# A three-layer interaction network on TensorE: order of the first units, hidden stores and tail rearranged

## The diff under test

Seven edits. (1) B(-3) and B(-2) are emptied one step earlier than before (after the products of B(-2) and of B(-1)), B(-1) keeps its place, and A(0) is emptied one offset earlier. (2) The four first loads of shifted x are no longer issued together: the third waits for the first to have landed, the fourth for the second. (3) The x turns of chunk 0 move from (0,4), (0,14), (1,4) to (-3,3), (1,4), (2,4), their stores with them; the gathers of chunk 1 start at the second offset of step 2 instead of step 1. (4) Stores of hidden are issued by ScalarE, B's at offset 13 and A's at offset 24 of a step; SyncE keeps two quarters of B(-3) and B(-2). (5) The first loads of A(0) come in an explicit order. (6) C(64) accumulates in A's accumulators, and C(63) is emptied after the first products of C(64). (7) The transposes and copies of the sums of all but the last chunk's last two quarters, and the first layer's matmuls of the first two quarters for its first two row groups, come before the last sums are ready.

```diff
 def turn_at(c, n):
     if c == 0:
-        return [(-4, 0), (0, 4), (0, 14), (1, 4)][n]
+        return [(-4, 0), (-AHEAD, QB), (1, 4), (2, 4)][n]
...
 def fetch_at(c, f):
     if c == 1:
-        return 1 + f // 4, (4, 10, 16, 22)[f % 4]
+        return 2 + (f + 1) // 4, (4, 10, 16, 22)[(f + 1) % 4]
...
-EARLY_EVAC = {("B", -3): (-1, QB), ("B", -2): (0, QB), ("B", -1): (0, QB + 2), ("A", 0): (1, QB + 2)}
-SHARED_STORE = ("B", -AHEAD)
-EARLY_USER = {("B", -1): ("B", -3), ("B", 0): ("B", -2), ("C", 1): ("B", 0)}
-EARLY_ACC = {("B", -3): "B", ("B", -2): "C", ("B", -1): "B", ("B", 0): "C"}
+STORE_AT = {"B": 13, "A": 24}
+EARLY_EVAC = {("B", -3): (-2, QB), ("B", -2): (-1, QB), ("B", -1): (0, QB + 2), ("A", 0): (1, QB + 1),
+              ("C", BLOCKS - 1): (BLOCKS, QB + QA + 2)}
+EARLY_STORE = {("B", -3): (-2, QB), ("B", -2): (-1, QB), ("B", -1): (0, QB + 4), ("A", 0): (1, QB + 3)}
+SHARED_STORE = (("B", -3), ("B", -2))
+EARLY_USER = {("B", -1): ("B", -3), ("B", 0): ("B", -2), ("C", 1): ("B", 0), ("C", BLOCKS): ("A", BLOCKS - 1)}
+EARLY_ACC = {("B", -3): "B", ("B", -2): "C", ("B", -1): "B", ("B", 0): "C", ("C", BLOCKS): "A"}
+EARLY_COPIES = ((0, 0, CHUNKS), (1, 0, CHUNKS), (2, 0, CHUNKS - 1), (3, 0, CHUNKS - 1))
+LATE_COPIES = ((2, CHUNKS - 1, CHUNKS), (3, CHUNKS - 1, CHUNKS))
...
         # SyncE
-            for i in range(-AHEAD, 1):
-                load_shifted(i)
-            for i in range(-AHEAD, BLOCKS + 1):
-                repeat_x("A", i + 1)
-                load_pair("A", i, 4)
-                for kind, j in EARLY_EVAC:
-                    if kind == "B" and EARLY_EVAC[kind, j][0] == i:
-                        store_hidden(kind, j)
+            load_shifted(-3)
+            load_shifted(-2)
+            for q in range(QB):
+                sp.wait_ge(first_loaded[q], 16)
+            load_shifted(-1)
+            store_x(1, (0,))
+            sp.wait_ge(xs_loaded[block_of("B", -2) % AHEAD], 16)
+            load_shifted(0)
+            store_shared("B", -3)
+            store_x(1, (1,))
+            repeat_x("A", 0)
+            load_pair("A", 0, 0)
+            store_shared("B", -2)
+            for p in range(1, 4):
+                load_pair("A", 0, p)
+            load_extra("A", 0)
+            load_pair("A", 0, 4)
+            store_x(1, (2, 3))
+            for i in range(BLOCKS + 1):
+                if i:
+                    repeat_x("A", i + 1)
+                    load_pair("A", i, 4)
                 for p in range(4):
                     load_pair("C", i, p)
                     if (i, 4) in TURNS:
                         store_x(TURNS[i, 4], (p,))
-                if i >= 0:
-                    load_shifted(i + 1)
-                if ("B", i) not in EARLY_EVAC:
-                    store_hidden("B", i)
+                load_shifted(i + 1)
+                if i == 0:
+                    repeat_x("A", 1)
...
-                store_hidden("A", i)
...
         # ScalarE
+            def store_hidden(kind, i):
+
+                act.wait_ge(hidden_turned, HIDDEN[kind, i])
+                for dst, src in hidden_quarters(kind, i, range(2 if (kind, i) in SHARED_STORE else 0, 4)):
+                    act.dma_start(dst, src).then_inc(hidden_stored, 16)
...
+                    if (i, o) == (BLOCKS + 1, 0):
+                        for n, (k, c0, c1) in enumerate(EARLY_COPIES):
+                            act.wait_ge(top_t, n + 1)
+                            copy_sums(k, c0, c1)
...
+                        if exists(kind, j) and EARLY_STORE.get((kind, j), (j, STORE_AT[kind])) == (i, o):
+                            store_hidden(kind, j)
...
         # TensorE
+                    if (i, o) == (BLOCKS, max(DVE_LOW)):
+                        pe.wait_ge(pooled_done, PHASE["C", BLOCKS - 1])
+                        for k in range(4):
+                            turn_sums(k, range(CHUNKS if k < 2 else CHUNKS - 1))
+            pe.wait_ge(top_loaded, 6 * 16)
+            pe.wait_ge(top_copied, 2)
+            for m in range(2):
+                first_top(m, range(2))
             pe.wait_ge(pooled_done, len(PHASE))
...
+            for k in range(2, 4):
+                turn_sums(k, range(CHUNKS - 1, CHUNKS))
+            for m in range(2, 4):
+                first_top(m, range(2))
+            pe.wait_ge(top_copied, 6)
             for m in range(4):
-                for k in range(4):
-                    last = pe.matmul(h1_ps[m], w1t[:, k, m * P:(m + 1) * P], ht[:, k, :], start=(k == 0), stop=(k == 3))
-                last.then_inc(top_mm, 1)
+                first_top(m, range(2, 4)).then_inc(top_mm, 1)
```

More of the change, by code:

```diff
@@ L199, in build @@
         b2t = xs_flat[:, 1030:1032]
-        ht = hr_flat[0:KTOP, 0:2048].rearrange("p (k n) -> p k n", k=4)
+        ht = xb_flat[0:KTOP, 0:2048].rearrange("p (k n) -> p k n", k=4)
         h1 = zf_flat[:, 0:2048].rearrange("p (k n) -> p k n", k=4)
@@ L203, in build @@
         y_row = zf_flat[0:1, 3072:3584]
-        turn_ps = [acc["B"][:, 0, :], acc["B"][:, 1, :], acc["A"][:, 0, :], acc["A"][:, 1, :]]
+        turn_ps = [acc["B"][:, 0, :], acc["B"][:, 1, :], acc["C"][:, 0, :], acc["C"][:, 1, :]]
         zps = acc["B"][:, :, :].rearrange("p e n -> p (e n)")[:, 0:TG * COLS].rearrange("p (t c) -> p t c", t=TG)
@@ L211, in build @@
                    for k, v in x_homes.items()}
-        h1_ps = [acc["C"][:, 0, :], acc["C"][:, 1, :], xps_flat[:, 0:512], xps_flat[:, 512:1024]]
+        h1_ps = [xps_flat[:, 0:512], xps_flat[:, 512:1024], acc["A"][:, 0, :], acc["A"][:, 1, :]]
         h2_ps = [acc["B"][:, 0, :], acc["B"][:, 1, :]]
-        y_ps = acc["A"][:, 0, :]
+        y_ps = acc["C"][:, 0, :]
         ids_loaded = sem("ids_loaded")
@@ L368, in repeat_x, with store_shared @@
                              ).then_inc(xb_loaded[kind], 16)
-            def store_hidden(kind, i):
-                if not exists(kind, i):
-                    return
+            def store_shared(kind, i):
                 sp.wait_ge(hidden_turned, HIDDEN[kind, i])
-                for dst, src in hidden_quarters(kind, i, range(2 if (kind, i) == SHARED_STORE else 4)):
+                for dst, src in hidden_quarters(kind, i, range(2)):
                     sp.dma_start(dst, src).then_inc(hidden_stored, 16)
@@ L445, in _ @@
                     load_pair("A", i + 1, p)
-                    for o in (14, 16):
-                        if (i, o) in TURNS:
-                            store_x(TURNS[i, o], (p,))
-                store_hidden("A", i)
+                    if (i, 16) in TURNS:
+                        store_x(TURNS[i, 16], (p,))
                 load_extra("A", i + 1)
@@ L456, in _ @@
                         sp.dma_start(dst, src).then_inc(top_loaded, 16)
-            sp.wait_ge(z_done, N_GRANULES)
+            sp.wait_ge(x_spread, len(SPREAD))
             sp.dma_start(ht[HALF:KTOP, :, :], dense_t).then_inc(top_loaded, 16)
@@ L591, in take_hidden, with copy_sums @@
                 act.activation(taken[:, :, 0:HALF], acc[acc_of(kind, i)][:, :, 0:HALF], ACT.Relu).then_inc(hidden_taken, 1)
+            def store_hidden(kind, i):
+                act.wait_ge(hidden_turned, HIDDEN[kind, i])
+                for dst, src in hidden_quarters(kind, i, range(2 if (kind, i) in SHARED_STORE else 0, 4)):
+                    act.dma_start(dst, src).then_inc(hidden_stored, 16)
+            def copy_sums(k, c0, c1):
+                act.activation(ht[0:HALF, k, c0 * P:c1 * P], turn_ps[k][0:HALF, c0 * P:c1 * P], ACT.Copy
+                               ).then_inc(top_copied, 1)
             act.wait_ge(ones_ready, 3)
@@ L620, in _ @@
                         high_part(kind, i, q)
-            for k in range(4):
[L623 to L627, removed]
+            for n, (k, c0, c1) in enumerate(LATE_COPIES):
+                act.wait_ge(top_t, len(EARLY_COPIES) + n + 1)
+                copy_sums(k, c0, c1)
             act.wait_ge(top_loaded, 6 * 16)
@@ L840, in granule, with turn_sums, first_top @@
                 last.then_inc(pe_used, 1)
+            def turn_sums(k, chunks):
+                for c in chunks:
+                    last = pe.matmul(turn_ps[k][0:HALF, c * P:(c + 1) * P], pooled[:, c, k * HALF:(k + 1) * HALF],
+                                     ident[:, :], start=True, stop=True, is_transpose=True)
+                last.then_inc(top_t, 1)
+            def first_top(m, ks):
+                for k in ks:
+                    last = pe.matmul(h1_ps[m], w1t[:, k, m * P:(m + 1) * P], ht[:, k, :], start=(k == 0), stop=(k == 3))
+                return last
             for i in range(-AHEAD, BLOCKS + 1):
@@ L846, in _ @@
                         granule(kind, i, q)
-            pe.wait_ge(pooled_done, len(PHASE))
[L849 to L855, removed]
+                    if (i, o) == (BLOCKS, max(DVE_LOW)):
[6 more added lines that the diff above has]
+                first_top(m, range(2))
+            pe.wait_ge(pooled_done, len(PHASE))
+            for k in range(2, 4):
```

(5 more changed lines are left out.)

## What the kernel has to compute

```python
for i in range(3):
    z = jnp.einsum('bmd,bnd->bmnd', x, hidden).reshape(B, -1, D)
    cur = jax.nn.relu(jnp.einsum('bcd,co->bod', z, Ws[i]) + bs[i][None, :, None])
    if i != 2:
        hidden, direct = cur[:, :100, :], cur[:, 100:, :]
    else:
        direct = cur
    finals.append(direct)
z = jnp.sum(jnp.concatenate(finals, axis=1), axis=-1)     # 512 x 400
h = jnp.concatenate([z, dense_ctx], axis=1)               # 512 x 416
h = jnp.maximum(h @ W_top1 + b_top1, 0.0)
h = jnp.maximum(h @ W_top2 + b_top2, 0.0)
y = h @ W_top3
```

## Where the time went without the edit

| | |
|---|---|
| time, median of 3 | 2733.21 us (2732.79 to 2733.59) |
| profiled execution: its own time / span of its trace | 2733.22 / 2731.1 us |
| PE busy | 2634.4 us, 96% |
| DVE busy | 1967.7 us, 72% |
| ACT busy | 1534.5 us, 56% |
| POOL busy | 2152.6 us, 79% |
| chain that ended last | PE 93%, POOL 2%, SPq 1%, issue 1%, DMA 1% |

### One profiled run, no edit

One profiled execution on the slowest core, in us unless ns is written; L12 is line 12 of the kernel. 1 busy time (PEld: TensorE's weight loads), 2 busy tenths in 40 slices (PEclk: granted clock), 3 DMA queues, 4 the chain that ended last, 5 costly groups with the idle time before them and its releaser, 6 DMA issues.

```text
span 2731.1 us, 50351 instructions
## 1 busy us (share of the span) xinstructions
PE 2634.4 (96%) x17756; PEld 2614.5 (96%) x17756; DVE 1967.7 (72%) x2729; ACT 1534.5 (56%) x2286; POOL 2152.6 (79%) x1376
## 2 busy tenths in 40 slices
PE   1699999999999999999999999999999999999998
PEld 1689999999999999999999999999999999999996
DVE  3477777777777777777777777777777777777773
ACT  4355555555555555555655555555555555555552
POOL 5588888877888888877888888887877877777772
PEclk9899999999999999999999999999999999999999
DMA  4443443444444444444444344444444434434340
GB/s 156 116 138 111 128 131 109 131 124 128 131 125 122 118 129 122 117 126 128 128 129 129 110 130 128 115 125 125 129 125 127 123 113 126 129 109 128 101 114 23
DMA packets 331216, 331.39 MB, mean 121 GB/s; under 512 B 197180, under 2 KB 223025, under 8 KB 330855
## 3 DMA queue, kind: packets, MB, share of 16 engines
q1 hardware_dynamic: 324275, 325.41, 41.6%
q0 software_dynamic: 4992, 2.57, 0.6%
q10 hardware_dynamic: 1696, 0.20, 0.0%
HBM read 307.07 MB, written 20.97 MB: 120 GB/s over the span
## 4 chain that ended last, share of the span: by engine, by line
PE 93%; POOL 2%; SPq 1%; issue 1%; DMA 1%; DVE 0%; ACT 0%; ACTq 0%; DVEq 0%; POOLq 0%
PE acc_C L829 27%; PE acc_A L829 26%; PE acc_C L837 16%; PE acc_A L837 15%; PE acc_B L829 5%; PE acc_B L837 3%; POOL x_gathered L468 1%; POOL z_low L484 1%; SPq L325 0%; DMA x_repeated<-x_transposed_dram 0%; DMA hidden_dram_B<-hidden_transposed 0%; PE acc_C L858 0%; SPq L399 0%; PE acc_B L863 0%; PE x_spread L858 0%
## 5 line engine op out<-in xcount | busy, mean ns | idle before, releaser
L484 POOL TENSOR_TENSOR z_low<-z_full,z_high 128x768 fp32r<-128x768 f32 (+3 forms) x1216 | 2003.2, 1673 | 510.7 <-ACT z_high L537 505.2
L537 ACT ACTIVATE z_high<-z_full 128x768 fp32r<-128x768 f32 (+3 forms) x1216 | 937.5, 776 | 662.8 <-PE acc_A L837 214.6
L724 DVE TENSOR_TENSOR z_full<-x_spread,hidden_repeated 128x768 f32<-128x768 f32 x896 | 824.0, 949 | 204.3 <-issue 179.1
L829 PE MATMUL acc_C<-weights,z_high 128*128 128x400 f32 (+1 forms) x3996 | 858.2, 348 | 11.0 <-ACT z_high L537 6.9
L829 PE MATMUL acc_A<-weights,z_high 128*128 128x400 f32 x3968 | 848.5, 347 | 13.6 <-DVE pooled L766 11.3
L829 PEld LDWEIGHTS acc_C<-weights,z_high 128*128 128x128 f32 (+1 forms) x3996 | 687.0, 190 | 11.5 <-DVE pooled L766 4.2
L829 PEld LDWEIGHTS acc_A<-weights,z_high 128*128 128x128 f32 x3968 | 679.6, 190 | 14.0 <-DVE pooled L766 11.5
L837 PEld LDWEIGHTS acc_C<-weights,z_low 128*128 128x128 f32 (+1 forms) x3996 | 552.2, 191 | 0.8 <-POOL z_low L484 0.8
L837 PE MATMUL acc_C<-weights,z_low 128*128 128x200 f32 (+1 forms) x3996 | 550.2, 271 | 0.2 <-POOL z_low L484 0.2
L837 PEld LDWEIGHTS acc_A<-weights,z_low 128*128 128x128 f32 x3968 | 545.4, 191 | 5.0 <-POOL z_low L484 3.7
L837 PE MATMUL acc_A<-weights,z_low 128*128 128x200 f32 x3968 | 545.1, 271 | 2.4 <-POOL z_low L484 2.4
(11 more groups left out here) (81 smaller groups left out, 586.7 us busy)
## 6 DMA issues: line engine op xcount, KB each, us to landing
hidden_repeated<-hidden_dram_B SPq DMA_DIRECT2D x320, 240.0 KB
hidden_repeated<-hidden_dram_A SPq DMA_DIRECT2D x320, 240.0 KB
x_shifted<-x_transposed_dram SPq DMA_DIRECT2D x61, 819.0 KB
x_repeated<-x_transposed_dram SPq DMA_DIRECT2D x128, 360.0 KB
hidden_dram_A<-hidden_transposed SPq DMA_DIRECT2D x256, 32.0 KB
hidden_dram_B<-hidden_transposed SPq DMA_DIRECT2D x254, 32.0 KB
x_repeated<-x_transposed_dram SPq DMA_DIRECT2D x128, 60.0 KB
x_three_times<-x_transposed_dram SPq DMA_DIRECT2D x62, 117.0 KB
```

Of the source, the lines that this page charges most:

```text
L484: pool.tensor_tensor(zl[0:k, s, 0:n, :], full_of(*key)[0:k, 0:n, :], zh[0:k, s, 0:n, :].bitcast(f32), ALU.subtract).then_inc(low_pool, 1)
L537: act.activation(zh[0:k, s, 0:n, :], full_of(*key)[0:k, 0:n, :], ACT.Copy).then_inc(zh_done, 1)
L724: dve.tensor_tensor(full_of(*key), xps[:, 0:J, :], hr[:, k % HR_SLOTS, q % 2, :].unsqueeze(1).to_broadcast([P, J, COLS]), ALU.mult).then_i ...
L829: pe.matmul(halves[:, e, 0:2 * UNITS], zh[0:k_high, s, u, e * P:(e + 1) * P], weights[0:k_high, w, :], start=(q == 0 and u == 0), stop=False)
```

## Forecast, written ahead of the run

The prediction took TensorE to bound the kernel, with gains only where it idles at the two ends. From 2733 us it took 24 at the start and 11 at the tail: 2698 us, range 2689 to 2713.

## Timing with the edit

Faster: a run takes 1.1% less time than it did.

The kernel takes 2702.24 us (2700.93 to 2702.97, 4 runs) against 2733.00 us before (the median with a fourth execution, 2728.16 us): 30.8 us less, a ratio of 0.9891 with a 95% interval of 0.9879 to 0.9904. The profiled execution took 2702.96 us, its span is 2701.2 us.

The account below looks back on a forecast made before the run.

Parts of the forecast that it names:

- TensorE bounds the kernel and only its idle time at the two ends can be won: Whole kernel: TensorE busy 96% of the span, its matmul rate alone setting the time between about 240 and 2675 us.
- A(0) to A(1) shrinks from 42.5 to about 28 us: Start: moving the x turn and emptying A(0) ahead of the second product saves 15 us.
- A(0) starts about 9 us sooner, near 88 us: Start: x loads in turn and earlier emptying of B(-3) let its hidden rows be stored and loaded about 9 us sooner.
- The start saves 24 us in sum: Start: sum of 15 us from A(0) to A(1) and about 9 us from A(0)'s earlier start.
- C(64) in A's accumulators saves 6.5 us: Tail: other accumulators remove the last unit's wait of 3.8 us; 6.5 us saved with the slow low-clock matmuls.
- The gap before the dense network saves 4.5 us: Tail: early copies and about 3.5 us of the first two row groups' work fill the 4.9 us gap; 4.5 us saved.
- The store issues on ScalarE cost nothing: Each block: ScalarE issues eight stores, but is busy 56% with six slots between it and TensorE; nothing counted.
- The rival of 1 us lost in each block: 64 blocks: store issues hold back high parts and starve GpSimd, giving about 2762 us; chance of slower 0.04.

## Afterwards

### Why the prediction was right

The main cause, 14.1 of the 30.8 us: before, VectorE's x turns (its transposes of gathered x) in the first two steps stood behind stores of x that SyncE had not yet issued, and TensorE waited for VectorE. The kernel before with nothing changed but the places of the turns, their stores and the next gathers took 2717.96 us instead of 2732.04. The rebuilt tail gives 9.5 us by the traces, and what is left, 6 to 7 us, goes to the other edits at the start, of which the earlier emptying is the likely one. The terms of the prediction add up to 35 us saved.

The turn that held A(1) ran at 134.26 us, behind a wait of 8.18 us for the stores of the turn before it. SyncE issued the last four of these from 131.20 us on, behind the hidden loads and stores in its order (trace of the kernel before):

```profile
131.20 1.73 SPq L325 DMA_DIRECT2D x_transposed_dram<-x_transposed  x4
```

- **TensorE bounds the kernel and only its idle time at the two ends can be won: right.** In both traces TensorE is busy all of the time from 240 to 2600 us. Up to the end of C(63) 20.5 us are saved, behind it 9.5.
- **A(0) to A(1) shrinks from 42.5 to about 28 us, because the x turn is moved and A(0) is emptied sooner: right in its mechanism, and larger.** It took 24.1 us, so 18.4 were saved and not 15. The wait at the turn fell from 8.18 us to none, the one ahead of A(1) from 11.31 us to 0.4. Either edit takes the wait from A(1)'s first granule: with the turns moved alone it was 1.07 us, with the turns put back and the emptying left early 0.54. But in the second case the next granule waited 3.99 us, so the time goes by the turns.
- **A(0) starts about 9 us sooner, near 88 us, because its hidden rows come sooner: wrong.** It started at 94.14 us, 2.7 sooner. The step took the hidden rows for what A(0) waits for. The hidden of B(-3) was indeed ready for its store 3.9 us sooner (its transpose on VectorE began at 77.17 us, before at 81.09). But A(0) follows B(0) on TensorE without a gap in both traces, and B(0) started only 1.3 us sooner (89.17 us, before 90.44). Before, B(0) waited for the late emptying of B(-2). After, two things are ready at the same time, near 87 us, as the rows below this list show. One is B(0)'s own x spread, which stood on ScalarE behind the issue of two hidden stores that the change had put there. The other is the repeated x of A(0), whose load had to wait until B(-1) had read its own x from that buffer, and whose spread stands ahead of B(0)'s high parts on ScalarE. Taking one away gains nothing: with the first hidden stores issued by SyncE alone ScalarE waited 4.80 us for the repeated x, whose load now stood behind four x stores, A(0) started at 95.86 us, and the kernel took 2701.82 us. With the four first loads of shifted x issued together again it took 2701.08 us: the loads in turn, counted in this step, carry nothing. The step was 6.3 us too high, and the one before it 3.4 too low.
- **The start saves 24 us in sum: 20.5.** About half of the error on A(0)'s start is made good by luck, by the other error; 0.6 us more are lost between the start of A(1) and the end of C(63).
- **C(64) in A's accumulators saves 6.5 us: mis-sized, 4.6 us.** The gap of 3.82 us and the slow first matmuls are gone, which is worth 6.0 us. But 14 of the 16 transposes of the sums now run inside C(64), 1.45 us (2672.27 to 2673.72), and the prediction charged them nowhere.
- **The gap before the dense network saves 4.5 us: right, 4.9.** Four first-layer pieces of 3.6 us follow each other with only the last two transposes between, and the emptying of C(64) passes under the first.
- **The store issues on ScalarE cost nothing: right in the time.** Four issues took ScalarE's queue 2.56 us, and TensorE waited for nothing between 300 and 2600 us. Only the first issues held ScalarE up where it mattered (2.53 us ahead of B(0)'s x spread), and without them something else bound. Nor do the stores gain by themselves: with all but the first of them on SyncE again the kernel took 2702.36 us. The rival of 1 us lost in each block did not appear.

The rows for the start of B(0) and A(0) in the kernel after (the memset ends B(-1)'s use of the buffer of repeated x, and SyncE issues A(0)'s load at once):

```profile
82.14 0.48 DVE L825 MEMSET x_repeated<- 128x512 f32 x1 [0.17 <-DVE z_full L728]
82.65 0.84 SPq L368 DMA_DIRECT2D x_repeated<-x_transposed_dram  x1
84.71 1.91 ACTq L613 DMA_DIRECT2D hidden_dram_B<-hidden_transposed  x2
86.72 0.39 ACT L568 ACTIVATE x_spread<-x_three_times 118x256 f32<-118x256 f32 x1 [2.53 <-issue]
87.29 0.60 ACT L586 ACTIVATE x_spread<-x_repeated 128x512 f32<-128x512 f32 x1 [0.18 <-DMA x_repeated<-x_transposed_dram]
```

Late in the same trace the stores are harmless: the high part of the last granule comes late, and TensorE's matmuls go on from slots filled earlier.

```profile
2645.36 0.85 ACT L553 ACTIVATE z_high<-z_full 128x768 fp32r<-128x768 f32 x1 [0.84 <-DVE z_full L749]
2645.37 2.56 ACTq L613 DMA_DIRECT2D hidden_dram_A<-hidden_transposed  x4
...
2648.03 0.42 ACT L553 ACTIVATE z_high<-z_full 128x256 fp32r<-128x256 f32 x1 [1.82 <-issue]
2648.35 1.27 PE L854 MATMUL acc_C<-weights,z_high 128*128 128x400 f32 x6
```

The Trainium skill (DMA: Bandwidth & Descriptors, section "Issuing engines are not separate DMA queues") says that DMAs of all issuing engines run on the same 16 DMA engines, and that issuing from several saves only the sequencer's time. The runs agree with the second half: four issues take 2.59 us on SyncE and 2.56 on ScalarE. Moving them was worth 5.5 us while x stores stood behind them in SyncE's order, and 0.1 us with the turns, and so the x stores, placed earlier. No run here shows which engines carried them.

What the low clock costs: before, five matmuls took 2.00 us behind the gap of 3.82 us, where six take 1.28 us in the kernel after. The Trainium skill (TensorE: Matmul & The Clock Gate, part 1, "What's actually happening") says that the throttled state is the default and activity releases it; the trace agrees, with a granted clock of 0.85 over the 20 us behind the gap and 1.00 without a gap.

What stays open: how the remaining 6 to 7 us of the start divide. From the kernel with only the turns moved (2717.96 us) to the one with the stores of hidden from B(-1) on left on SyncE (2702.36 us) it is 15.6 us; 9.5 are the tail, 6.1 the rest. The traces point to the emptying: from B(-2) to A(0) TensorE took 24.0 us with only the turns moved and 19.5 in the kernel after, and in the first B(0) waited for the emptying of B(-2). The rows, first with only the turns moved, then of the kernel after:

```profile
88.01 2.37 PE L830 MATMUL acc_C<-weights,z_high 118*128 118x400 f32 x6 [5.38 <-DVE pooled L767]
...
89.17 1.33 PE L854 MATMUL acc_C<-weights,z_high 118*128 118x400 f32 x6 [2.26 <-ACT z_high L553]
```

But no run moved the emptying alone, and none the tail alone; of these parts only the loads in turn were run by themselves, and they give nothing. The kernel with the old tail and only the turns moved spent 53.4 us behind C(63), against 54.5 before and 45.1 after, so the tail's share is 8.3 to 9.5 us. Nor did a run take away both things that hold up B(0) and A(0) at once.

### What to carry to other kernels

An engine that works in a fixed order passes each of its waits on to all that comes behind: put what depends on a store that is still to come as early as its own data allow, or behind the work that others wait for. When several edits aim at one end of a kernel, they often shorten the same wait (here 12.9 us for the turns and 5.5 for the stores singly, 13.0 together), so their gains must not be added. Before promising an earlier start, follow every input of the first instruction back to its issue, and the buffer that it lands in to its last reader, not only the input that the change speeds up; and work moved off the tail into the body is paid for in the body.

### What the runs showed beyond that

The start varies from execution to execution: the kernel with only the turns moved took 2713.15 to 2718.96 us and, in another set of runs, the kernel before 2728.37 to 2735.31, while the steady part takes the same matmuls in the same time. In the eight traces B(-2), the second unit, started between 71.1 and 74.6 us, whether the first four loads of shifted x had been issued together (71.11, 71.82, 74.48) or in turn (72.07 to 74.64): issuing fewer at once did not bring the second one in sooner. A difference of 3 us in the starts of two traces may be this alone, so here distances from B(-2) are the safer measure: to A(0) it is 22.4 us before and 19.5 after.
